# Two cross-attention layers on eight cores: value bias rows broadcast by TensorE, passes of the split products regrouped, engine orders new

## The edit

The round trip of the bias rows through DRAM goes. Their load, now the first, puts five copies of the eight rows on 40 partitions. ScalarE rounds them to a high part, VectorE puts the low part on partitions 32 to 39, and one matmul for each piece, with a broadcast column of a selection matrix as weights, gives the row on 128 partitions, in a bank of the projections; ScalarE copies it out. Four row buffers take the place of three, two of them in tiles that the entry attention has finished with. The three passes of a product each run over the whole grain instead of inside it, with a wait of its own ahead of each, and the part that is made last is used last. The first key piece is loaded in two halves. Four more filler matmuls stand at the start, and the written orders of all engines are new.

```diff
-KEYS, VALUES, ROWS, QUERIES = 5, 4, 3, 3
+KEYS, VALUES, ROWS, QUERIES = 5, 4, 4, 3
 "tensor":
-  fill 6, context, l0_keys, l0_values, l0_queries 0, l0_queries 1, k 0, k 1, l0_scores 0, ...
+  fill 6, fill 4, context, r 0, r 1, l0_keys, l0_values, k 0, l0_queries 0, l0_queries 1, k 1, ...
 "scalar":
-  context, l0_keys, split_hi first 0, split_hi first 1, l0_queries 0, ...
+  rows_hi, context, split_hi first 0, r 0, r 1, l0_keys, split_hi first 1, k 0, ...
 "sync":
-  ctx, l0w, x, load k 0, load k 1, load k 2, load v 0, rows, load k 3, prm, load q 1, load v 1,
-  store_rows, load q 0, load k 4, row 0, row 1, load o 1, ...
+  rows, ctx, l0w, first, load k 0, x, load k 1, load k 2, prm, load k 3, load v 0, load v 1, load q 0,
+  bo, load q 1, load k 4, load q 2, ...
 # sync
-                    if step == "store_rows":
-                        sp.wait_ge(rows_subtracted, 1)
-                        sp.dma_start(bvd_dram, bias_rows[:, 0, :]).then_inc(rows_stored, 16)
-                    if step == "row":
-                        n, = at
-                        sp.wait_ge(rows_stored, 16)
-                        if n >= ROWS:
-                            sp.wait_ge(evac["v"], B * (n - ROWS + 1))
-                        sp.dma_start(bvd[:, n % ROWS, :], bvd_dram[n].partition_broadcast(P)).then_inc(row_loaded[n % ROWS], 16)
+                        sp.dma_start(bias_rows, rows_all.partition_broadcast(ROW_LO // SETS + 1)).then_inc(in_loaded["rows"], 16)
+                    if step == "first":
+                        sp.dma_start(half_of(raw_slot(("k", 0))[0], 0), half_of(w_all[1, 0], 0)).then_inc(in_loaded["first"], 16)
 # tensor, a grain of keys or queries
-                        for i in range(2):
-                            h0 = (2 * half + i) * K
-                            for c in range(C):
-                                w = [t[:, c * GC + h0:c * GC + h0 + K] for t in part(kind, n)]
-                                m = [t[:, c, :] for t in src]
-                                mm = passes(pe, bank_of(grain)[:, i * R:(i + 1) * R], w, m, c == 0, c == C - 1)
+                        def products_of(w, m):
+                            for i in range(2):
+                                h0 = (2 * half + i) * K
+                                for c in range(C):
+                                    mm = pe.matmul(out_ap[:, i * R:(i + 1) * R], part(kind, n)[w][:, c * GC + h0:c * GC + h0 + K],
+                                                   src[m][:, c, :], ...)
+                        products_of(0, 0)
+                        if kind == "k":
+                            pe.wait_ge(ctxT_lo, 1)
+                        products_of(0, 1)
+                        pe.wait_ge(*lo_count(low))
+                        mm = products_of(1, 0)
+                def row_broadcast(n):
+                    ...
+                    pe.wait_ge(rows_split, 1)
+                    pe.matmul(bank_of(("r", n))[:, :], row_sel[:, n:n + 1].to_broadcast([ROW_LO + SETS, P]), row_parts[:, :],
+                              start=True, stop=True).then_inc(done["r"], 1)
 # tensor, outputs of a unit (the last product of the MLP alike, with g_hi and g_split)
+                        pe.wait_ge(cT_hi, u + 1)
+                        products_of(0, 0)
                         pe.wait_ge(*lo_count(("o", n)))
+                        products_of(0, 1)
                         pe.wait_ge(cT_split, u + 1)
+                        products_of(1, 0).then_inc(out_done, 1)
 # scalar
+                    if step == "rows_hi":
+                        act.wait_ge(rows_subtracted, 1)
+                        act.activation(row_parts[:, :], bias_rows[:, 0, :], ACT.Identity).then_inc(rows_hi, 1)
+                    if step == "r":
+                        ...
+                        act.activation(bvd[n % ROWS], bank_of(("r", n))[:, :], ACT.Identity).then_inc(evac["r"], 1)
 # vector
+                    if step == "rows_lo":
+                        ...
+                        dve.tensor_tensor(row_parts[lo, :], bias_rows[lo, 0, :], row_parts[lo, :].bitcast(f32),
+                                          ALU.subtract).then_inc(rows_split, 1)
```

More of the change, by code:

```diff
@@ L32 @@
 EPS = 1e-5
+ROW_LO = 32
 PB = 16
@@ new lines @@
+    "vector": """
+        rows_lo, context, split_lo first 0, l0_keys, l0_queries 0, l0_queries 1, split_lo k 1, l0_max 0,
+        l0_max 1, split_lo k 2, l0_norm 0, l0_norm 1, l0_out 0, stats 0 0, split_lo v 0, xn 0 0, l0_out 1,
+        stats 0 1, v 0, xn 0 1, split_lo v 1, v 1, norm_out 0 0, norm_out 0 1, norm_lo 0 0, norm_lo 0 1, v
+        2, v 3, q 0, q 1, q 2, max 0, recip 0, q 3, max 1, split_lo o 2, split_lo v 2, recip 1, q 4, max 2,
+        v 4, max 3, q 5, v 5, recip 2, values 0, q 6, recip 3, q 7, max 4, split_lo k 5, recip 4, values 1,
+        split_lo o 0, max 5, ctx_lo 0, recip 5, values 2, v 6, max 6, v 7, ctx_lo 1, values 3, recip 6,
+        ctx_lo 2, split_lo k 7, split_lo q 4, max 7, split_lo k 6, ctx_lo 3, recip 7, v 8, v 9, values 4,
+        values 5, v 10, ctx_lo 4, split_lo v 7, v 11, ctx_lo 5, split_lo v 6, values 6, ctx_lo 6, add 0 0,
+        values 7, stats 1 0, ctx_lo 7, xn 1 0, add 0 1, stats 1 1, norm_out 1 0, xn 1 1, norm_lo 1 0,
+        norm_out 1 1, norm_lo 1 1, q 8, q 9, q 10, q 11, max 8, split_lo q 7, recip 8, q 12, max 9, q 13,
+        max 10, recip 9, recip 10, values 8, max 11, split_lo o 5, q 14, q 15, recip 11, split_lo o 6, v 12,
+        max 12, values 9, v 13, v 14, max 13, ctx_lo 8, ctx_lo 9, recip 12, values 10, recip 13, values 11,
+        max 14, ctx_lo 10, ctx_lo 11, split_lo o 7, values 12, max 15, v 15, recip 14, recip 15, values 13,
+        ctx_lo 12, split_lo v 8, ctx_lo 13, values 14, add 1 0, stats 2 0, ctx_lo 14, values 15, xn 2 0,
+        ctx_lo 15, norm_out 2 0, add 1 1, stats 2 1, xn 2 1, gelu 0 0 0, gelu 0 0 1, norm_out 2 1, gelu 0 1
+        0, gelu 0 1 1, gelu 1 0 0, gelu 1 0 1, gelu 1 1 0, y 0, gelu 1 1 1, y 1""",
@@ new lines @@
+    "gpsimd": """
+        rows, split_lo first 1, split_lo k 3, bq, rstd 0 0, rstd 0 1, key_column 0, split_lo q 0, key_column
+        1, key_column 2, residual_bias 0 0, residual_bias 0 1, split_lo q 1, split_lo k 4, split_lo q 2,
+        norm 0, key_column 3, split_lo o 1, split_lo v 3, norm 1, key_column 4, split_lo q 3, norm 2, norm
+        3, norm 4, norm 5, key_column 5, split_lo q 5, split_lo v 4, key_column 6, norm 6, split_lo v 5,
+        split_lo o 3, norm 7, rstd 1 0, key_column 7, rstd 1 1, split_lo q 6, norm 8, split_lo o 4,
+        residual_bias 1 0, residual_bias 1 1, norm 9, norm 10, norm 11, norm 12, norm 13, norm 14, norm 15,
+        rstd 2 0, rstd 2 1, residual_bias 2 0, split_lo v 9, residual_bias 2 1""",
@@ L134 @@
+    "sync": """
+        rows, ctx, l0w, first, load k 0, x, load k 1, load k 2, prm, load k 3, load v 0, load v 1, load q 0,
+        bo, load q 1, load k 4, load q 2, load v 2, load o 2, load v 3, load o 1, load q 3, load k 5, load q
+        5, load k 6, load o 0, load k 7, load q 4, load v 4, load o 3, load v 5, load v 6, load v 7, load q
+        6, load o 4, load q 7, load o 7, load v 9, load o 5, load o 6, load v 8, fc1w""",
 }
@@ L144, in pieces_of @@
     return [step[1:] for step in steps(engine) if step[0] == part]
-GRAINS = [step for step in steps("tensor") if step[0] in ("k", "v", "q")]
+GRAINS = [step for step in steps("tensor") if step[0] in ("k", "v", "q", "r")]
 LOADS = [step[1:] for step in steps("sync") if step[0] == "load"]
@@ L211, in xattn @@
         pT0 = QT[:, 1, :, :].rearrange("p (b n) d -> p b n d", b=B)
-        bias_rows = V[0:SETS, VALUES - 1, :, :]
+        bvd = [bvd_own[:, n, :] for n in range(ROWS - 2)] + [cin[:, :, :].rearrange("p b d -> p (b d)"),
+                                                             vT0[:, :, :, :].rearrange("p b m c -> p (b m c)")]
+        bias_rows = V[0:ROW_LO + SETS, VALUES - 1, :, :]
         w_fc1 = V[:, 0:C, :, :].rearrange("p c b f -> p c (b f)")
@@ L217, in xattn @@
         gs = [t[:, 0:B, :] for t in W["k"]]
-        in_loaded = {k: sem(f"{k}_loaded") for k in ("ctx", "l0w", "x", "prm", "bo", "fc1", "rows")}
+        in_loaded = {k: sem(f"{k}_loaded") for k in ("first", "ctx", "l0w", "x", "prm", "bo", "fc1", "rows")}
         raw_loaded = [sem(f"raw_loaded{i}") for i in range(RAW)]
@@ L222, in xattn @@
         split_lo = {engine: sem(f"split_lo_by_{engine}") for engine in LO}
-        row_loaded = [sem(f"row_loaded{i}") for i in range(ROWS)]
-        rows_subtracted, rows_stored = sem("rows_subtracted"), sem("rows_stored")
+        rows_subtracted, rows_hi, rows_split = sem("rows_subtracted"), sem("rows_hi"), sem("rows_split")
         const_ready, kcol_ready, zeros_ready = sem("const_ready"), sem("kcol_ready"), sem("zeros_ready")
@@ L239, in xattn @@
         lnT_done, ln_scaled, ln_hi, hT_ready = sem("lnT_done"), sem("ln_scaled"), sem("ln_hi"), sem("hT_ready")
-        done = {k: sem(f"{k}_done") for k in ("q", "k", "v")}
```

(127 more changed lines are left out.)

114 lines of the change are left out of this document (52 added, 62 removed).

## What the kernel has to compute

```python
# entry attention: x and context (16, 128, 256)
q = einsum('bcn,dc->bnd', x, Wq) + bq;  k, v alike from the context
x = einsum('bcm,bnm->bcn', v, softmax(q @ k)) + x
# twice: cross-attention, 16 heads of 128, 128 context tokens and one bias token
h  = layer_norm(x, scale, offset)
qh = h @ wq + bq;  kh = ctx @ wk + bk;  vh = ctx @ wv + bv
kh = concat(kh, bias_k);  vh = concat(vh, bias_v)        # one token more
x  = x + (softmax(qh @ kh / sqrt(128)) @ vh) @ wo + bo
# at the end
x  = x + gelu(layer_norm(x) @ w_fc1 + b_fc1) @ w_fc2 + b_fc2
```

## The kernel as it stood

| | before |
|---|---|
| median of 3 runs | 167.44 us (165.99 to 168.72) |
| the profiled execution: its time / span of its slowest core | 168.66 us / 166.8 us |
| spans of the 8 cores | 161.6 to 166.8 us |
| granted TensorE clock, core 0 | 0.98 |
| TensorE busy | 156.0 us, 94% |
| VectorE / ScalarE / GpSimd busy | 115.0 / 97.5 / 60.7 us |
| moved by DMA | 22.63 MB |
| chain that ended last: TensorE / DMA | 66% / 15% |

### One profiled run, no edit

One profiled execution on the slowest core, in us unless ns is written; L12 is line 12 of the kernel. 1 busy time (PEld: TensorE's weight loads), 2 busy tenths in 40 slices (PEclk: granted clock), 3 DMA queues, 4 the chain that ended last, 5 costly groups with the idle time before them and its releaser, 6 DMA issues.

```text
span 166.8 us, 3243 instructions; the slowest of 8 cores (161.6 to 166.8 us)
## 1 busy us (share of the span) xinstructions
PE 156.0 (94%) x1166; PEld 146.3 (88%) x1166; DVE 115.0 (69%) x211; ACT 97.5 (58%) x250; POOL 60.7 (36%) x58
## 2 busy tenths in 40 slices
PE   7849899999878999999999999999999999999993
PEld 6549788899657999989999999999999989999893
DVE  0155849978649658989285669793886589656881
ACT  3366988642549569594458447279347879612340
POOL 1033923557927716340720210024027734031700
PEclk9987999999997899999999999999999999999999
DMA  3999389889996959536342004403000000500001
GB/s 121 202 332 289 127 263 166 316 160 121 322 304 165 297 171 322 224 131 206 151 147 108 0 0 148 168 4 126 2 4 0 2 0 12 244 0 6 0 0 63
DMA packets 7511, 22.63 MB, mean 136 GB/s; under 512 B 824, under 2 KB 1848, under 8 KB 7368
## 3 DMA queue, kind: packets, MB, share of 16 engines
q1 hardware_dynamic: 7488, 22.43, 44.4%
q10 hardware_dynamic: 8, 0.00, 0.0%
HBM read 22.15 MB, written 0.28 MB: 134 GB/s over the span
## 4 chain that ended last, share of the span: by engine, by line
PE 66%; DMA 15%; POOL 5%; ACT 4%; DVE 3%; SPq 3%; issue 2%; DVEq 0%
PE bank L284 41%; DMA raw<-w_all 15%; PE bank L548 8%; PE bank L524 7%; PE bank L535 4%; PE bank L577 4%; POOL wq_lo L292 1%; POOL wk_lo L292 1%; SPq L330 1%; ACT wq_hi L606 1%; POOL ln_rstd L385 1%; ACT kT L649 1%; ACT wk_hi L606 1%; PE bank L506 1%; POOL v L374 1%
## 5 line engine op out<-in xcount | busy, mean ns | idle before, releaser
L395 POOL TENSOR_TENSOR prob<-prob,rinv 128x512 f32<-128x512 f32 x16 | 18.4, 1154 | 47.5 <-DVE rinv L795 47.5
L660 ACT ACTIVATE prob<-bank,nmax 128x129 f32<-128x129 f32 x64 | 22.7, 368 | 12.7 <-DVE nmax L788 11.7
L284 PE MATMUL bank<-ctxT_hi,wk_hi 128*128 128x256 f32 x64 | 19.3, 301 | 2.6 <-DVE wk_lo L292 2.4
L524 PE MATMUL bank<-kT,qT 128*128 128x129 f32 x128 | 17.9, 280 | 1.5 <-ACT prob L660 1.3
L284 PE MATMUL bank<-wo_hi,cTs_hi 128*128 128x256 f32 x64 | 19.0, 297 | 0.0
L524 PEld LDWEIGHTS bank<-kT,qT 128*128 128x128 f32 x128 | 16.2, 191 | 3.2 <-issue 2.3
L284 PE MATMUL bank<-hT_hi,wq_hi 128*128 128x256 f32 x64 | 19.0, 296 | 0.0
L284 PE MATMUL bank<-ctxT_lo,wk_hi 128*128 128x256 f32 x64 | 18.6, 290 | 0.0
L284 PE MATMUL bank<-ctxT_hi,wk_lo 128*128 128x256 f32 x64 | 18.5, 289 | 0.0
L284 PE MATMUL bank<-hT_hi,wq_lo 128*128 128x256 f32 x64 | 18.3, 285 | 0.0
L284 PE MATMUL bank<-hT_lo,wq_hi 128*128 128x256 f32 x64 | 18.3, 285 | 0.0
(11 more groups left out here) (103 smaller groups left out, 426.2 us busy)
## 6 DMA issues: line engine op xcount, KB each, us to landing
raw<-w_all SPq DMA_DIRECT2D x34, 512.0 KB, 7.0
bv_less_bias_v<-bv_less_bias_v_rows SPq DMA_DIRECT2D x8, 256.0 KB, 8.0
v<-fc_in SPq DMA_DIRECT2D x1, 1024.0 KB, 4.8
bo_rows<-bo_all SPq DMA_DIRECT2D x1, 384.0 KB, 11.8
cin<-ctx_in SPq DMA_DIRECT2D x1, 256.0 KB, 3.3
x<-x_in SPq DMA_DIRECT2D x1, 256.0 KB, 5.5
out<-x SPq DMA_DIRECT2D x2, 128.0 KB, 1.7
l0w_sb<-l0w SPq DMA_DIRECT2D x1, 145.5 KB, 3.1
```

Source lines behind the costliest of these rows:

```text
L284: mm = pe.matmul(out_ap, w[a], m[b], start=first and n == 0, stop=last and n == 2)
L395: pool.tensor_tensor(prob[:, u % 2, :, 0:P], prob[:, u % 2, :, 0:P], rinv[:, u % 2, :].unsqueeze(2).to_broadcast([P, HG, P]), ALU.mult).th ...
L524: mm = pe.matmul(score_ps[half][:, j * TS:(j + 1) * TS], QT[:, n % QUERIES, h, b * P:(b + 1) * P], KT[:, n % KEYS, h, b, :], start=True, s ...
L660: last = act.activation(prob[:, u % 2, h, :], score_ps[half][:, j * TS:(j + 1) * TS], ACT.Exp, bias=nmax[:, u % 2, half, j:j + 1], accum_o ...
```

## Timing with the edit

Change in run time: +9.1%.

| | before | after |
|---|---|---|
| median | 168.08 us (165.99 to 169.33, 4 runs) | 182.32 us (181.93 to 197.28, 4 runs) |
| ratio to before | 1 | 1.0905, 95% interval 1.0855 to 1.0956 |
| spans of the 8 cores | 161.6 to 166.8 us | 179.2 to 179.9 us |
| granted TensorE clock, core 0 | 0.98 | 0.951 |
| GpSimd busy | 60.7 us | 72.2 us |

The run of 197.28 us is a disturbed one; the ratio leaves such runs out. The kernel is 9% slower, 14 to 15 us, and all cores are alike in it.

What follows compares the result with a forecast made beforehand. TensorE was taken to bound the kernel once fed, so the front could move: 167.4 - 2.1 - 2.5 - 0.7 + 1.8 + 0.5 = 164.4, and with shorter weight-load waits 163.6 us, range 160.6 to 167.3.

Steps and rivals of the forecast that it cites:

- strongest counter-case: Before 30 us: dense in-order ScalarE delays weight splits behind row copies, TensorE stalls as before at low clock; 171 us, slower 0.06.
- The start: Up to the first key load: 818 KB asked for instead of 1170 KB, first half lands earlier; -2.1 us.
- The copies of ScalarE: Eight row copies of 0.60 us, hidden except at the start, where they hold the first keys' bank; +0.5 us.
- The middle term: Eight 256 KB broadcasts go; TensorE is short of 2 to 3 us of work from 42 to 54 us; -2.5 us.
- The row broadcasts: Eight added 512-column matmuls on TensorE at 0.23 us from start to start; +1.8 us.
- The regrouped passes: At the two norms and the last products, which can start on high parts; -0.7 us.

## Afterwards

### Why the prediction was wrong

Forecast were 163.6 us and a gain; measured were 182.32 us and a loss of 9%.

**The main cause was not in the prediction at all: more low parts on GpSimd, which stops VectorE.** A low part is what is left of a weight piece after its rounding; VectorE or GpSimd subtracts it. The new orders give GpSimd 15 whole weight pieces to make low parts of instead of 10, and VectorE operations with their inputs in SBUF stand still while GpSimd works on one. That made the first norm's steps 2.2 and 4.0 us longer (2.63 us instead of 0.41, 4.78 us instead of 0.76) and made VectorE the pacing engine from 77 to 93 us. Shown from both sides: with six low parts moved back to VectorE, and nothing else, the changed kernel went from 182.32 to 173.94 us; with five moved to GpSimd in the kernel before, and nothing else, that went to 173.62 us, a ratio of 1.037 (1.027 to 1.047). That the low parts came late from the slower engine is not the reason: in both kernels with the larger share on GpSimd, TensorE waited for none of them on any core. The page before held a warning: the low part of the context had a mean of 810 ns, where one alone takes 0.68 us.

```profile
L811 DVE TENSOR_TENSOR cTs_lo<-cT,cTs_hi 128x512 fp32r<-128x512 f32 x16 | 13.0, 810 | 3.7 <-ACT cTs_hi L674 3.7
```

**The step that failed: the sum has no term for what the new orders move between the engines.** It spoke of the orders only for the start, and so put at nothing, without a reason, a change of 6 to 8 us. Its strongest counter-case was put on ScalarE, which was to hold back the splits behind the row copies. ScalarE grew by 3.6 us, from 97.5 to 101.1 us, and holds 4% of the chain that ended last before and after. The engine to look at was GpSimd, which grew from 60.7 to 72.2 us. One part of that case came: the clock was low at the start, 0.50 from 10 to 15 us.

**The clock fell with the waits.** Over the span the granted clock of core 0 is 0.951 after the change and 0.98 before. With its two levels, 2.4 and 1.2 GHz, that makes some 17.6 us at the lower one instead of 6.7, and so at most 5.5 us of TensorE's work lost, an estimate from these averages and the spans. TensorE had waited ahead of each low stretch: 1.48 us ahead of 8.84 us, 0.88 and 1.30 us ahead of 35.80 us, 1.96 us ahead of 42.38 us, 2.51 us ahead of 92.58 us. With the low parts back on VectorE the clock was 0.98, and with a sound start as well it was 1.00, and there the kernel was still 2.5% slower than before the change. So the clock is part of how the waits cost time; how large a part, no run separates.

**The start, forecast as 2.1 us earlier, came 2.5 us later.** The smaller first load helps where nothing stands ahead of it: with the row work moved behind it, the first key product began at 7.86 us, against 10.81 us before the change. In the change the row load was asked for first, and the high part of the first keys began at 8.89 us, as soon as its half had landed, beside 9.40 us before: 0.5 us, not 2.1. (By the prediction's own numbers, 7.19 less 1.7 us for 1170 KB, the 352 KB fewer are worth 1.7 us.) The key product itself began at 13.30 us, since TensorE goes in order and its list has two row broadcasts ahead, whose input passes through a load, GpSimd, ScalarE and VectorE, and since the entry attention's products behind them ran at the low clock. The copies of ScalarE were counted there, the way to them was not. With the first keys early but the low part of the rows late, the broadcasts stood 3.72 us and the kernel took 183.83 us; with the low parts back on VectorE a sound start gave 2.1 us, 173.94 to 171.85 us.

**The middle term, 2.5 us from less DMA traffic, is not seen as a gain.** The traffic fell as forecast, 22.63 to 20.65 MB, and ScalarE's waits for weight pieces to land went from 14.9 us in all to 0.4. But loads wait for a raw buffer, and a buffer comes free with its low part: the queue waited 39.6 us in all for GpSimd's low parts of the queries, against 11.0 us before, and for low parts of all kinds 102 us against 72. No run takes the broadcast loads away alone, so what that is worth stays open.

**The row broadcasts, 1.8 us for eight, were too small a term.** A 512-column matmul of a value pass is 0.23 us from start to start, but a row broadcast, with other weights on 40 partitions, took 0.42 to 0.43 us to the next instruction at full clock, which makes 3.4 us for eight. In an order that wasn't made for them each also takes a bank turn: with the changed code under the old orders, and so the old share of GpSimd, the grain behind a broadcast waited up to 1.8 us and the kernel took 176.72 us, a ratio of 1.052 (1.041 to 1.064). With the low parts and the start both mended in the new orders about 4 us over the kernel before were left (1.025, 1.015 to 1.034). The broadcasts' own 3.4 us would fill most of it, but that is a sum and was not tested by a run.

**The regrouped passes, forecast at 0.7 us, brought nothing to be measured**: alone in the kernel before 0.998 (0.993 to 1.003). That interval holds the forecast too, so this step stays undecided.

### What to carry to other kernels

When a diff brings new orders or new lists for the engines, count first what each engine has on its list, before and after: here the larger share on GpSimd cost 6 to 8 us of the 14 to 15. A low part moved from VectorE to GpSimd took twice its time (2.4 us instead of 1.21) and also stopped VectorE for that time; keep long GpSimd operations away from stretches where short VectorE operations with SBUF inputs are on the chain. A step whose input passes through several engines goes onto the list of an in-order engine only where that input is surely there, and a short step that takes a turn of a two-bank rotation makes the next one wait.

### What was not expected of the hardware

- Operations stretch by whole instructions of the other engine. Two low parts of 256 columns, 0.42 us each alone, took 4.78 us behind two back-to-back GpSimd subtractions of 2.39 and 2.56 us. The same held for a VectorE operation with one SBUF tensor as its input (2.63 us instead of 0.41), and not for those that read a PSUM bank with one SBUF tensor (0.68 to 0.69 us).
- The profile counts this standing still as busy time. VectorE's busy time fell from 120.2 to 114.6 us when it was given 7 us more work.
- The record of the granted clock can miss a low stretch. On core 5 of the changed kernel it reads 1.00 from 5 to 15 us, but the entry projection took 1.99 us there, as on core 0 at 0.50 (2.00 us), and not 1.02 us as before the change.
- The pace of 256-column matmuls changed in the course of a run at a granted clock of 1.00: with the passes regrouped alone, twelve took 1.36 us at 37 us and 1.42 us at 101 us on core 0. What sets it stays open. A 32-byte offset of the operands, made in the kernel before, went with 1.42 us where there had been 1.36, but undone in the changed kernel with its low parts back on VectorE it gave 1.44 us and not 1.36; the time followed neither.
